# Values copied to SBUF by ScalarE, and one sum over neighbours for output and denominator

**Profiler page.** How to read it: one execution, slowest core, us unless ns; L and a number is a source line. 1 busy time by engine, 2 the same in 40 slices (tenths; PEclk the granted TensorE clock), 3 DMA queues, 4 the chain that set the end, 5 groups by cost and what they waited for, 6 DMA issues and landing times.

```text
span 1616.2 us, 29642 instructions
## 1 busy us (share of the span) xinstructions
PE 1310.9 (81%) x8816; PEld 1085.2 (67%) x8816; DVE 1363.5 (84%) x4210; ACT 764.6 (47%) x1985; POOL 1064.7 (66%) x1036
## 2 busy tenths in 40 slices
PE   2345577988989888988889788988889898989887
PEld 1344475766768676867768576876768586867574
DVE  2587898989999998999899898999899999998422
ACT  0213325555555545564455545555454645564533
POOL 2777777777767777677757677677767777672000
PEclk9966798999999999999999999999999999999998
DMA  4333433334333334233333334233333433331000
GB/s 127 112 112 97 125 95 122 95 104 121 105 119 107 120 101 134 81 109 115 106 107 104 117 100 127 84 105 119 104 114 102 126 95 109 92 106 36 6 6 9
DMA packets 75197, 160.55 MB, mean 99 GB/s; under 512 B 38672, under 2 KB 40080, under 8 KB 72848
## 3 DMA queue, kind: packets, MB, share of 16 engines
q0 software_dynamic: 49152, 134.28, 28.4%
q1 hardware_dynamic: 25872, 24.19, 4.9%
HBM read 153.89 MB, written 4.51 MB: 98 GB/s over the span
## 4 chain that ended last, share of the span: by engine, by line
PE 31%; DVE 28%; issue 19%; POOL 15%; ACT 3%; DVEq 1%; DMA 1%; SPq 0%; POOLq 0%; ACTq 0%
POOL G L418 15%; PE kv L476 7%; PE ring L604 6%; DVE G L1115 5%; PE pB L531 3%; DVE g L1130 3%; PE ring L580 3%; PE pA L444 2%; DVE av L1164 2%; DVE prodv L1157 2%; PE ring L576 2%; PE ring L606 2%; DVE states L1235 1%; DVE scores L1143 1%; PE tbank L465 1%
## 5 line engine op out<-in xcount | busy, mean ns | idle before, releaser
L418 POOL DMA_INDIRECT G<-in_fm_rows,idx x1024 | 1057.4, 1033 | 401.1 <-issue 307.1
L476 PE MATMUL kv<-wkv,sT 128*128 128x128 f32 x2048 | 295.8, 305 | 168.5 <-DVE prodv L1157 160.2
L476 PEld LDWEIGHTS kv<-wkv,sT 128*128 128x128 f32 x2048 | 272.3, 214 | 199.5 <-DVE prodv L1157 103.7
L1115 DVE TENSOR_TENSOR G<-G,w 128x512 f32<-128x512 f32 x432 | 291.8, 681 | 35.2 <-DMA G<-in_fm_rows,idx 35.2
L836 ACT ACTIVATE a<-ring,b 128x384 f32<-128x384 f32 x288 | 166.1, 580 | 166.1 <-PE ring L580 111.3
L773 ACT ACTIVATE G<-G,w 128x64 f32<-128x64 f32 x640 | 161.0, 335 | 155.3 <-DMA G<-in_fm_rows,idx 155.3
L764 ACT ACTIVATE sT<-tbank 128x512 f32<-128x512 f32 x256 | 136.9, 585 | 106.9 <-PE tbank L465 106.6
L1130 DVE TENSOR_TENSOR g<-G 128x512 f32<-128x512 f32 x256 | 173.5, 680 | 0.4 <-ACT G L773 0.4
L465 PE MATMUL tbank<-ident,g 128*128 128x128 f32 x1024 | 138.7, 280 | 18.1 <-DVE g L1130 17.9
L576 PE MATMUL ring<-X,w 128*128 128x384 f32 x288 | 124.7, 543 | 29.1 <-DVE a L1340 13.6
L465 PEld LDWEIGHTS tbank<-ident,g 128*128 128x128 f32 x1024 | 121.2, 147 | 25.8 <-DVE g L1130 20.6
(11 more groups left out here) (135 smaller groups left out, 2122.3 us busy)
## 6 DMA issues: line engine op xcount, KB each, us to landing
qc<-in_qcorn SPq DMA_DIRECT2D x16, 1024.0 KB
G<-in_fm_rows,idx POOLq DMA_INDIRECT x1024
out<-fin SPq DMA_DIRECT2D x32, 96.0 KB
corner_w<-in_wtab SPq DMA_DIRECT2D x1, 1024.0 KB, 7.0
out<-fin SPq DMA_DIRECT2D x16, 64.0 KB
w<-in_w_in SPq DMA_DIRECT2D x2, 192.0 KB, 2.6
H<-in_txt SPq DMA_DIRECT2D x16, 19.2 KB
out<-fin SPq DMA_DIRECT2D x16, 19.2 KB
```

The lines of the kernel that those rows point to most:

```text
L418: nc.gpsimd.indirect_dma_start(out=G[:, t, k * 4 * CH:(k + 1) * 4 * CH], out_offset=None, in_=fm_rows, in_offset=bass.IndirectOffsetOnAxis ...
L476: mm = nc.tensor.matmul(kv[:, k, :], sT[t % 2][:, k, :], wkv[:], start=True, stop=True)
L1115: V.tensor_tensor(view, view, w4[par][:, t, 4 * k:4 * (k + PIECE)].unsqueeze(2).to_broadcast([P, 4 * PIECE, CH]), ALU.mult).then_inc(g_wei ...
```

**Old kernel.**

| what | value |
|---|---|
| time, median of 3 runs | 1620.58 us (1619.27 to 1620.71) |
| profiled execution, its own time | 1618.25 us |
| span of that profile | 1616.2 us |
| granted TensorE clock, mean | 0.954 |
| VectorE (DVE) busy | 1363.5 us, 84% |
| TensorE (PE) busy | 1310.9 us, 81% |
| GpSimd (POOL) busy | 1064.7 us, 66% |
| ScalarE (ACT) busy | 764.6 us, 47% |
| PE's projection into kv, L476: idle before it | 168.5 us, of which 160.2 us for DVE's product with the values, L1157 |
| DVE's sum over scores, L1143, 128x64 from 128x512, contiguous | 680 ns each, x128 |
| DVE's product with the values, L1157 | 678 ns each, x128 |
| ACT's move of turned samples, L764, PSUM to SBUF, 128x512 | 585 ns each, x256 |
| DVE's gate product, L1340: idle before it | 55.7 us, for PE |
| ACT's scaling, L773: idle before it | 155.3 us, for the gather |

**Computes.**

```python
sampled = bilinear_sample(feature_map, sampling_points)
keys = jnp.einsum('bnpc,dc->bnpd', sampled, W_k)
values = jnp.einsum('bnpc,dc->bnpd', sampled, W_v)
...
scores = jnp.einsum('bnhd,bnphd->bnhp', q, k) / jnp.sqrt(jnp.float32(dh))
attn = jax.nn.softmax(scores, axis=-1)
out = jnp.einsum('bnhp,bnphd->bnhd', attn, v).reshape(B, Nq, C)
```

**Modification.** ScalarE gets one more instruction per tile, `move_values`, after the scaling and ahead of the move of samples: it copies the values of the next tile from `kv` to the SBUF tile `vS`, as channels x points. VectorE's first product of a tile now waits for that copy and not for `kv` alone. The product with the values reads `vS`. Probabilities lie behind the products in one tile, so that one sum over neighbours gives 64 channels and 8 denominators, 72 sums of 8; the sum that gave the denominators is gone. Scores are laid out as heads x points. TensorE's projection waits for the product with the keys of the tile before in place of the product with the values.

```diff
-        prodk = sb("prodk", [P, POINTS, CH])
-        prodv = sb("prodv", [P, POINTS, CH])
-        scores = sb("scores", [P, POINTS, HEADS])
+        prodv = sb("prodv", [P, CH + HEADS, POINTS])
+        probs = prodv[:, CH:CH + HEADS, :]
+        scores = sb("scores", [P, HEADS, POINTS])
+        prodk = prodv[:, 0:CH, :].rearrange("p a b -> p (a b)").rearrange("p (k c) -> p k c", c=CH)
+        vS = sb("vS", [P, CH, POINTS])
...
             def project(n, t):
                 if due(n):
-                    pe.wait_ge(av_done, n)
+                    pe.wait_ge(qk_done, n)
...
+            def move_values(n, t):
+                if due(n):
+                    act.wait_ge(av_done, n)
+                act.wait_ge(kv_full, 2 * n + 2)
+                nc.scalar.activation(vS[:].rearrange("p c k -> p k c"), kv[:, :, CH:2 * CH], ACT.Copy).then_inc(v_moved, 1)
...
                         scale_samples(b + 1, 1 - par, t + 3 - TILES)
+                    if nxt or t < TILES - 1:
+                        move_values(TILES * b + t + 1, (t + 1) % TILES)
                     if nxt or t < TILES - 2:
                         move_samples(TILES * b + t + 2, (t + 2) % TILES)
...
             def scores_of(n, b, par, t):
-                dve.wait_ge(kv_full, 2 * n + 2)
+                dve.wait_ge(v_moved, n + 1)
...
-            def attend(n):
+            def attend(n, t):
                 dve.wait_ge(probs_ready, n + 1)
-                V.tensor_tensor(prodv[:].rearrange("p k (h d) -> p k h d", d=HD),
-                                kv[:, :, CH:2 * CH].rearrange("p k (h d) -> p k h d", d=HD),
-                                probs[:].unsqueeze(3).to_broadcast([P, POINTS, HEADS, HD]), ALU.mult).then_inc(av_done, 1)
-                V.tensor_reduce(den[:], probs[:].rearrange("p k h -> p h k"), AX.X, ALU.add).then_inc(den_done, 1)
+                V.tensor_tensor(prodv[:, 0:CH, :].rearrange("p (h d) k -> p h d k", d=HD),
+                                vS[:].rearrange("p (h d) k -> p h d k", d=HD),
+                                probs.unsqueeze(2).to_broadcast([P, HEADS, HD, POINTS]), ALU.mult).then_inc(av_done, 1)
 
             def attend_sum(n):
                 dve.wait_ge(av_done, n + 1)
-                V.tensor_reduce(av[:], prodv[:].rearrange("p k c -> p c k"), AX.X, ALU.add).then_inc(avsum_done, 1)
+                V.tensor_reduce(av[:], prodv[:], AX.X, ALU.add).then_inc(avsum_done, 1)
 
             def attend_recip(n):
-                dve.wait_ge(den_done, n + 1)
-                V.reciprocal(rden[:], den[:]).then_inc(rden_done, 1)
+                dve.wait_ge(avsum_done, n + 1)
+                V.reciprocal(rden[:], av[:, CH:CH + HEADS]).then_inc(rden_done, 1)
```

More of the change, by code:

```diff
@@ L196, in build @@
         sT = [sb(f"sT{k}", [P, POINTS, P]) for k in range(2)]
-        prodk = sb("prodk", [P, POINTS, CH])
-        prodv = sb("prodv", [P, POINTS, CH])
-        scores = sb("scores", [P, POINTS, HEADS])
+        prodv = sb("prodv", [P, CH + HEADS, POINTS])
[3 more added lines that the diff above has]
+        vS = sb("vS", [P, CH, POINTS])
         smax = sb("smax", [P, HEADS])
-        shifted = sb("shifted", [P, POINTS, HEADS])
-        probs = sb("probs", [P, POINTS, HEADS])
-        den = sb("den", [P, HEADS])
+        shifted = sb("shifted", [P, HEADS, POINTS])
         rden = sb("rden", [P, HEADS])
-        av = sb("av", [P, CH])
+        av = sb("av", [P, CH + HEADS])
         H = [sb(f"H{k}", [P, TOKT, CH]) for k in range(2)]
@@ L279, in build @@
         av_done = sem("av_done")
-        den_done = sem("den_done")
+        v_moved = sem("v_moved")
         avsum_done = sem("avsum_done")
@@ L775, in scale_samples @@
                     op.then_inc(g_scaled, 1)
+            def move_values(n, t):
[3 more added lines that the diff above has]
+                nc.scalar.activation(vS[:].rearrange("p c k -> p k c"), kv[:, :, CH:2 * CH], ACT.Copy).then_inc(v_moved, 1)
             def exponential(n):
                 act.wait_ge(shifted_ready, n + 1)
-                nc.scalar.activation(probs[:], shifted[:], ACT.Exp, scale=SM_SCALE).then_inc(probs_ready, 1)
+                nc.scalar.activation(probs, shifted[:], ACT.Exp, scale=SM_SCALE).then_inc(probs_ready, 1)
             def normalize1(s, par, tiles):
@@ L915, in start @@
                 move_samples(0, 0)
+                move_values(0, 0)
                 scale_samples(0, 0, 2)
@@ L1136, in scores_of @@
             def scores_of(n, b, par, t):
-                dve.wait_ge(kv_full, 2 * n + 2)
+                dve.wait_ge(v_moved, n + 1)
                 q = qo[par][:, t, 0:CH].unsqueeze(1).to_broadcast([P, POINTS, CH])
-                V.tensor_tensor(prodk[:], kv[:, :, 0:CH], q, ALU.mult).then_inc(qk_done, 1)
+                V.tensor_tensor(prodk, kv[:, :, 0:CH], q, ALU.mult).then_inc(qk_done, 1)
             def scores_sum(n):
                 dve.wait_ge(qk_done, n + 1)
-                V.tensor_reduce(scores[:], prodk[:].rearrange("p k (h d) -> p k h d", d=HD), AX.X,
+                V.tensor_reduce(scores[:].rearrange("p h k -> p k h"), prodk.rearrange("p k (h d) -> p k h d", d=HD), AX.X,
                                 ALU.add).then_inc(scores_done, 1)
@@ L1147, in scores_max @@
                 dve.wait_ge(scores_done, n + 1)
-                V.tensor_reduce(smax[:], scores[:].rearrange("p k h -> p h k"), AX.X, ALU.max).then_inc(max_done, 1)
+                V.tensor_reduce(smax[:], scores[:], AX.X, ALU.max).then_inc(max_done, 1)
             def scores_shift(n):
                 dve.wait_ge(max_done, n + 1)
-                V.tensor_tensor(shifted[:], scores[:], smax[:].unsqueeze(1).to_broadcast([P, POINTS, HEADS]),
+                V.tensor_tensor(shifted[:], scores[:], smax[:].unsqueeze(2).to_broadcast([P, HEADS, POINTS]),
@@ L1170, in attended @@
             def attended(n, par, t):
-                dve.wait_ge(avsum_done, n + 1)
                 dve.wait_ge(rden_done, n + 1)
                 V.tensor_tensor(H[par][:, t, :].rearrange("p (h d) -> p h d", d=HD),
-                                av[:].rearrange("p (h d) -> p h d", d=HD),
+                                av[:, 0:CH].rearrange("p (h d) -> p h d", d=HD),
                                 rden[:].unsqueeze(2).to_broadcast([P, HEADS, HD]), ALU.mult).then_inc(h_ready, 1)
@@ L1451, in body @@
                             fill(chains)
-                    attend(n)
+                    attend(n, t)
                     chains = chains + last
```

**Forecast.** VectorE, busy 84% of the span, was taken to bound the kernel. Against 5.6 us saved per batch stood 8 to 9 us of standstill: about 3 us per batch, some 45 us in all, giving 1665 us (range 1605 to 1715).

**After the run.** Slower: a run takes 12.7% more time than it did.

The changed kernel takes 1827.59 us (median of 4 runs, 1825.07 to 1829.2), beside 1620.64 us for the kernel before on the same chip: a ratio of 1.1273, 95% interval 1.1251 to 1.1296. It is slower by 207 us.

The account below looks back on a forecast made before the run.

Parts of the forecast that it names:

- three boundaries: Before tiles 6, 0 and 1, VectorE would stand still some 5, 2 and 3 us behind ScalarE's list with the copy.
- the stall: VectorE waiting at tile starts for ScalarE's copy: 10 us per batch, of which 8 to 9 us were kept.
- The copy at 0.6 us: ScalarE's added copy of values per tile: about 0.6 us, priced by the copy of samples at 585 ns.
- The relief by an earlier TensorE: Earlier TensorE pulls part of ScalarE's list forward, and some standstill overlaps existing VectorE waits: 10 us per batch becomes 8 to 9.
- The saving on VectorE: Shorter sums over neighbours and probabilities on VectorE: 0.45 us per tile, 3.6 us per batch, 57 us in all.
- The 2 us per batch foreseen at VectorE's waits for the experts: TensorE's projection no longer waits for the attend product, shortening VectorE's waits for the experts by perhaps 2 us per batch.
- the case that the copy is nearly always done in time: Early projection pulls ScalarE's list far forward, VectorE's saving stays whole: near 1570 us; chance of faster overall 0.22.

**Why the prediction was right in direction and wrong in size.**

**The main cause.** VectorE may not start a tile before ScalarE's copy of that tile's values, and the copy stands behind ScalarE's whole list for the tile before, part of which waits, through TensorE, for VectorE's late work in that same tile. This made VectorE idle for 344.9 us at the first product of its tiles. In the kernel before it was 22.1 us. With the copy moved to where the scores are already begun, so that only the later product with the values waits for it, that idle time was 19.2 us and the kernel took 1620.8 us in place of 1827.6, with the same copies at 1099 ns each. With the copy moved up by one step of the list and nothing else changed, the wait for it was 209.0 us and the kernel took 1704.8 us.

**Slower, and by which mechanism: right.** The prediction was 1665 us with 72% for slower; it named ScalarE's list and three boundaries, those before tiles 6, 0 and 1. These three are among the five that cost most.

**The step that failed: the stall, forecast at 10 us per batch and cut to 8 or 9.** Measured were 22.1 us per batch, against 1.1 us in the kernel before: 14.4 us at the three named boundaries and 7.7 us at others. Three things were wrong in the sum.

- *The copy at 0.6 us.* It was priced by the copy of samples at 585 ns, which writes its values one behind the other. This one writes them 32 bytes apart and took 1085 ns. Written in order (the values then lie in the wrong places), with nothing else changed, it took 582 ns and the kernel 1744.8 us, 83 us less. The Trainium skill, "ScalarE: Activation LUTs", section "What ACT_TABLE_LOAD costs", prices an ACTIVATE with immediate operands at 186 ns + 0.833 ns per element, which makes an estimate of 612 ns for 512; the copy in order at 582 ns agrees within 5%, the turned one at 1085 ns does not. The Trainium skill, "SBUF — State Buffer", section "Door 1: The DMA port swizzle", says that each access that crosses to a new 16-byte line pays a penalty; the 503 ns between the two copies agree in direction, and no run here tried other strides.
- *Boundaries left out.* Before tile 4 VectorE stood still for 5.2 us and before tile 2 for 2.0 us; the prediction counted neither. Yet the reading by which it priced its three (ScalarE ends its list later than VectorE begins the tile) gives these two as well in the trace of the kernel before. Below are the first products of tiles 4 and 2, each with the last step of ScalarE's list at which a copy would stand (start us, length us, instruction):

```profile
1014.27 0.69 DVE L1139 TENSOR_TENSOR prodk<-kv,qo 128x512 f32<-128x512 f32 x1
...
1016.11 2.01 ACT L773 ACTIVATE G<-G,w 128x64 f32<-128x64 f32 x8
...
1078.38 0.69 DVE L1139 TENSOR_TENSOR prodk<-kv,qo 128x512 f32<-128x512 f32 x1
...
1079.87 1.25 ACT L785 ACTIVATE x1n<-H,nmr,rstd 128x128 f32<-128x128 f32 x3
```

ScalarE ends 3.9 us after VectorE's product at tile 4 and 2.7 us after it at tile 2. An estimate from that trace, the same reading at all eight boundaries of twelve batches, gives 17.1 us per batch with a copy of 0.6 us behind the list and 19.9 us with one of 1085 ns. Measured were 16.8 us with the copy in order and 22.1 us with the turned one. So the reading gives the size of the sum, though not each tile (tile 2: 3.3 us by the reading, 1.5 us measured with the copy in order); the prediction applied it to three boundaries.

- *The relief by an earlier TensorE.* The prediction took 1 to 2 us per batch off because TensorE's projection, which no longer waits for the product with the values, would pull ScalarE's list forward and some of the stall would overlap with other waits. The projection's wait did fall from 168.5 to 35.3 us, but before tile 4 it was not what held ScalarE. ScalarE waits there for the experts' second layer, whose matmul on TensorE waits for a PSUM bank of the ring that the stages share, and that bank is freed by a scan that VectorE runs late in the tile. The wait went round to VectorE itself, so no earlier projection could shorten it. The stalls at tiles 0 and 1 came out at 3.9 and 5.2 us where 2 and 3 were forecast, and still at 2.7 and 3.7 us with the copy in order; the one at tile 6, forecast at 5, was 5.3 us.

**The saving on VectorE, forecast at 57 us: right in busy time, not to the end.** Busy time fell by 65 us, the joint sum took 729 ns (765 forecast). The 2 us per batch foreseen at VectorE's waits for the experts came about too: before their gate product it stood idle for 29.9 us in place of 55.7, 1.6 us per batch. But with no copy and no new wait the kernel took 1599.5 us, 19 us less than the 1618.7 of the kernel before beside it. GpSimd's gathers and the pauses between them fill 1360 us there, and GpSimd has 28% of the chain that ended last, after 15%. The 1570 us forecast for the case that the copy is nearly always done in time was therefore too low as well: with the stall taken away and the copy kept, the kernel took 1620.8 us. The page of before had both parts of GpSimd's time, 1057.4 us in gathers and 307.1 us idle for "issue", and the prediction did not count GpSimd.

**What stays open.** TensorE's mean granted clock fell from 0.954 to 0.893 of the full 2.4 GHz, a mix of that level and the 1.2 GHz level, and its matmuls grew with it (those of the experts' first layer from 543 to 650 ns). TensorE was busy 78% of the longer span, after 81%. The clock was 0.923 with the copy in order, 0.935 with the copy one step earlier and 0.945 with the stall removed, so it rises as the stall shrinks; how much of the 207 us goes through it was not separated. Why the copy in order and the copy one step earlier brought more than counted (33 to 43 us and 30 to 45 us) was not isolated either. That GpSimd's gathers hold back the saving of VectorE is argued from the traces. Why they grew longer wherever the values are copied to SBUF, to a mean of 1058 to 1072 ns from 1028 to 1033 ns, is open; in the changed kernel 43 of the 47 gathers of more than 1.5 us overlap VectorE's product with the values, which now reads SBUF alone, and in the kernel before 5 of 22 do. No run tested it.

**What to carry to other kernels.**

When an instruction is put at the end of one engine's list and becomes the gate of another engine's next round, price it by the time at which that list ends, step by step for every round, and follow each wait in the list to its source: if it leads back to the gated engine's late work, the loop is serial, and an earlier start of another engine does not shorten it; shorter or fewer steps within the loop do. Check every boundary, not only the ones that stand out. Let the consumer that needs the copy wait for it, not the first instruction of the round. And before a saving on the busiest engine is counted in full, add busy time and issue gaps of the next one: GpSimd was busy 66% of the span before, and with its gaps it was taken for 84%.

**What the runs showed of the hardware that was not expected.**

- ScalarE's copy of 512 fp32 values per partition from PSUM to SBUF took 1085 ns when it wrote them 32 bytes apart and 582 ns in order.
- VectorE's product of 512 values took 677 ns when it read the PSUM operand through the turned view (the neighbours of a channel, 512 bytes apart) and 678 ns in the order of the tile, while its sum over 512 values in SBUF took 1016 ns at a stride of 256 bytes and 680 ns contiguous.
